# Scattering messages to their sorted place and rebuilding the destination-to-source pass of a four-layer graph network on one Trainium2 core

## Chip, cores, metric

One Trainium2 chip, one of its cores. The metric is device time in microseconds (us), median of several executions of the whole kernel; lower is better. The engines are TensorE (PE), VectorE (DVE), ScalarE (ACT), GpSimd (POOL) and SyncE (SP). They run side by side and are ordered by semaphores alone.

## What is computed

A graph has N = 100,000 nodes with 64 features and E = 50,000 edges, sorted by destination. The node table goes through four residual layers; the change is in the first, a directed PNA convolution that is run in both directions:

```python
m    = einsum('etf,tfg->etg', [x[recv], x[send]], preW) + preb   # a message per edge
mean, mn, mx, std = segment mean / min / max / std of m over recv
amp  = log(deg + 1) / AVG_LOG
out  = [x, agg, agg * amp, agg / amp] @ postW + postb            # agg = [mean, mn, mx, std]
y_s2d = _pna(x, dst, src, ...)     # aggregated at the destinations: the edges come sorted
y_d2s = _pna(x, src, dst, ...)     # aggregated at the sources: needs the edges sorted by source
```

The three layers after it (a graph convolution, an edge-message layer, a two-step graph attention) are untouched.

## The kernel before

The edges are padded to 98 batches (`S.B`) of 512 (`BS`), each batch as four tiles (`TB`) of 128 partitions. The program is a row of passes, each a block of its own: its queues are drained and a barrier stands before the next. Those around the change are, in order of time:

1. `norm_count_pass` normalises the node table into `h0` and counts the edges' source keys; it also fills `keys.rows`, a (key, 0, slot, 0) record per edge.
2. `s2d_sort_pass` does two jobs per batch. It gathers both end nodes of each edge (POOL, eight indirect DMAs, L1407), turns them on PE, forms messages, scans them by destination on DVE and scatters the aggregated rows (four indirect DMAs, L1414). Beside that it finds each edge's rank in the order of sources, and POOL scatters the 16-byte record to `rows_b` at that rank (`place`, four indirect DMAs, L1422). The other direction's messages, computed on PE as `p_b`, are copied by ACT to `back` (L1574) and stored by SP in edge order to `msgs` (L1459). POOL works four batches (`LAG`) behind its gathers. All loops are unrolled.
3. `prepare_order` ("order_b") loads `rows_b` three times (shifted by one record, L423), marks where a source's run begins and ends, counts degrees, and turns slots, ends and counts for use by partition.
4. `pna_pass` for `d2s` is the part that is replaced. Per batch POOL gathers 512 message rows from `msgs` by slot (four indirect DMAs, L697) into the single buffer `ends`; PE turns them into `p_m` (L757); ACT makes `msg`, `pair` and `pen` (L784 to L796); DVE does two scans and the mean (L824 to L830), ACT the square (L802), DVE the variance (L834, L835), ACT the root (L804), PE the products `p_o` (L765, L766), DVE twelve small operations that combine them into `rows` (L846 to L850), and POOL scatters `rows` to `agg_b` (four indirect DMAs, L705). `ends`, `msg`, `pair`, `pen`, `p_m`, `p_o` and `rows` have one buffer each. PE's order is messages of batch g, then products of batch g-1.

`pna_out_pass` follows and reads `agg_a` and `agg_b`.

Of the kernel before, what the change touches and what calls it, by code (L numbers as in the profile page):

```python
# [19 lines left out]
P = 128  # L20
D = 64
TB = 4
BS = TB * P
# [10 lines left out]
DAW = D + 1  # L34
ZW = 2 * CJ * DAW // TB
# [614 lines left out]
def pna_pass(nc, S, K, side, table, index, gather_fields, end_field, flags, counts, aggregates, other=None):  # L650
# [3 lines left out]
    n = side.name  # L654
    per = len(gather_fields)
    with Stage(nc) as c:
        def sb(x, shape, dt=F32):
            return c.enter_context(nc.sbuf_tensor(f"{n}_{x}", shape, dt))

# [3 lines left out]
        def sem(x):  # L663
            return c.counter(f"{n}_{x}")

        ends = sb("ends", [P, TB, per, D])
        fl, pen = [sb(f"fl{u}", [P, 2, BS]) for u in range(2)], sb("pen", [P, BS])
        ht = sb("ht", [P, BS])
        msg, pair = sb("msg", [P, BS]), sb("pair", [P, BS])
        sums = sb("sums", [P, BS])  # L670
        tops, agg = ([sb(f"{x}{u}", [P, BS]) for u in range(2)] for x in ("tops", "agg"))
        square = sb("square", [P, BS])
        last_sum, last_top, sign = sb("last_sum", [P, 1]), sb("last_top", [P, 1]), sb("sign", [P, 1])
        back = sb("back", [P, TB, D])
        part = sb("part", [P, D])
        rows = sb("rows", [P, TB, DAW])
        p_t, p_m, p_b = ps("p_t", [P, BS]), ps("p_m", [P, BS]), ps("p_b", [P, TB, D])
        p_o = ps("p_o", [P, 2, 2, 256])

        gathered = [sem(f"gathered{k}") for k in range(TB)]  # L680
        flags_in = [sem(f"flags_in{u}") for u in range(2)]
        turned, scattered, ht_made, m_ready, x_made, b_ready, b_taken, \
            b_stored, pen_made, mean_made, square_made, var_made, std_made, out_ready, rows_made, own, init = (
                sem(x) for x in (
                    "turned", "scattered", "ht_made", "m_ready", "x_made",
                    "b_ready", "b_taken", "b_stored", "pen_made", "mean_made", "square_made",
                    "var_made", "std_made", "out_ready", "rows_made", "own", "init"))

        with nc.Block() as block:
            @block.gpsimd  # L690
            def _(pool):
                def gather(g):
                    for k in range(TB):
                        after(pool, turned, (g - 1) * TB + k + 1)
                        pool.nop(nofuse=True)
                        for j, f in enumerate(gather_fields):
                            pool.indirect_dma_start(  # L697
                                ends[:, k, j, :], None, table, slots_of(index, f, g, k)
                            ).then_inc(gathered[k], 16)

                def scatter(h):
                    for k in range(TB):
                        pool.wait_ge(rows_made, h * TB + k + 1)
                        pool.nop(nofuse=True)
                        pool.indirect_dma_start(aggregates, slots_of(index, end_field, h, k),  # L705
                                                rows[:, k, :], None, bounds_check=S.NP - 1, oob_is_err=False
                                                ).then_inc(scattered, 16)

                for g in range(S.B):
                    gather(g)  # L710
                    if g >= 2:
                        scatter(g - 2)
                scatter(S.B - 2)
                scatter(S.B - 1)
                for k in range(TB):
                    pool.wait_ge(gathered[k], 16 * per * S.B)
                pool.wait_ge(scattered, 16 * TB * S.B)

            @block.sync
            def _(sp):  # L720
                def body(g, u, m):
                    if not (isinstance(g, int) and g < 2):
                        sp.wait_ge(mean_made, g - 1)
                    sp.dma_start(fl[u][:, :, :], flags[0:2, bass.ds(g * BS, BS)].partition_broadcast(P)
                                 ).then_inc(flags_in[u], 16)
                    if other:
                        ready(sp, b_taken, g)
                        sp.dma_start(other[1][bass.ds(g * BS, BS), :].rearrange("(k p) f -> p k f", p=P),
                                     back[:, :, :]).then_inc(b_stored, 16)

                skewed(sp, S.B // 2, body, nothing)
                if other:
                    sp.wait_ge(b_stored, 16 * S.B)

            @block.tensor
            def _(pe):
                def messages(g, u, m):
                    if other:
                        before(pe, ht_made, g)
# [8 lines left out]
                        for k in range(TB):  # L748
                            ins = pe.matmul(p_b[:, k, :], ht[:, k * P:(k + 1) * P], other[0].pre[:, 0:D],
                                            start=True, stop=True)  # L750
# [2800 lines left out]
```

## Time and profile before

| | |
|---|---|
| median of 3 executions | 11714.21 us (11702.63 to 11715.26) |
| the profiled execution, its own time | 11707.38 us |
| its span in the trace | 11705.6 us |
| mean granted TensorE clock over the span | 0.714 of full speed |
| busy: PE 7377, weight loads 5501, DVE 7452, ACT 3199, POOL 6877 us | of 11705.6 us |
| `s2d_sort_pass` | 626 to about 2756 us of the span |
| "order_b" | about 2770 to 2803 us |
| `d2s` pass | 2803 to about 4008 us |

The profile is one execution, recorded instruction by instruction. "Busy" is time in which an engine runs an instruction; the DMA instructions of POOL count as busy while POOL writes their descriptors. "Idle before" is the time an engine stood still ahead of an instruction, with the event that released it; "issue" means that it waited for nothing that the profile shows.

### The profile page before, as it was taken

Reading aid. Unit: us, or ns where it says so; the run is one execution under the profiler, and the core shown is the slowest. Engines: PE = TensorE matmul, PEld = TensorE weight load, DVE = VectorE, ACT = ScalarE, POOL = GpSimd, SP = SyncE. Lnnn points to the kernel's source line nnn. Section 1 sums busy time; section 2 is a strip of 40 time slices with the busy share of each in tenths; the row PEclk is TensorE's granted clock in tenths of the full one; section 3 lists DMA queues with packets and bytes.
Section 4 is the critical chain, followed back from the end, with each engine's and each line's share of the span. In section 5 each row is a group of like instructions: output and inputs, shape, how many; then the busy total and the mean of one; then the engine's idle time right before and its main releaser. Section 6 shows DMA issues by size and latency. Waiting matters only on the chain. (4 is left out here: it accounts for less than half of the span.)

```text
span 11705.6 us, 129137 instructions
## 1 busy us (share of the span) xinstructions
PE 7377.2 (63%) x34406; PEld 5501.1 (47%) x34406; DVE 7451.7 (64%) x18794; ACT 3198.8 (27%) x5974; POOL 6877.4 (59%) x6374
## 2 busy tenths in 40 slices
PE   3556666664555575333465555557888888887776
PEld 2445555553444454222353222225666666665665
DVE  6978888886666685222694333335676777776665
ACT  0122222222333342000121000004776333332111
POOL 0067777775777403777206777772111777776777
PEclk8677777776666797555566666666777999996555
DMA  5333432222222384111342222222333223222222
GB/s 196 112 117 120 124 112 73 75 71 61 63 63 63 121 303 168 31 33 34 120 173 60 33 33 34 33 33 88 133 133 130 65 68 71 69 71 66 73 75 67
DMA packets 740797, 1043.53 MB, mean 89 GB/s; under 512 B 296013, under 2 KB 435324, under 8 KB 732885
## 3 DMA queue, kind: packets, MB, share of 16 engines
q1 hardware_dynamic: 431188, 598.10, 16.6%
q0 software_dynamic: 251408, 208.17, 8.9%
q10 hardware_dynamic: 57600, 230.22, 4.9%
q8 instruction: 259, 4.24, 0.2%
q14 instruction: 342, 2.79, 0.1%
HBM read 625.43 MB, written 436.10 MB: 91 GB/s over the span
## 5 line engine op out<-in xcount | busy, mean ns | idle before, releaser
L1512 PE MATMUL s2d_p_row<-s2d_at,s2d_hot_turned 128*128 128x208 f16 x3136 | 553.6, 366 | 772.0 <-DVE s2d_found L1676 771.4
L1407 POOL DMA_INDIRECT s2d_ends<-h,index_a x784 | 805.9, 1028 | 238.8 <-issue 238.8
L1884 POOL DMA_INDIRECT m_got<-ends,index_a x784 | 751.2, 958 | 238.8 <-issue 218.4
L1512 PEld LDWEIGHTS s2d_p_row<-s2d_at,s2d_hot_turned 128*128 128x128 f16 x3136 | 420.5, 140 | 879.6 <-issue 446.2
L1315 POOL DMA_INDIRECT gcn_got<-scaled,index_a x392 | 376.9, 961 | 678.1 <-POOLq L64 558.9
L1873 POOL DMA_INDIRECT base<-m_rows,m_target x392 | 656.9, 1676 | 124.2 <-issue 118.9
L1994 DVE TENSOR_TENSOR m_m<-m_p_m,m_got 128x64 f32<-128x64 f32 x98 | 22.0, 225 | 1035.1 <-DMA m_got<-ends,index_a 1035.1
L2301 POOL TENSOR_TENSOR v_hx<-v_x,weights_bias 128x1024 f32<-128x1024 f32 x50 | 119.7, 2395 | 931.1 <-DMA out_nodes<-v_ob 921.7
L1941 PE MATMUL m_p_o<-weights_sum_w,m_tot 16*128 16x64 f32 x784 | 187.1, 415 | 649.0 <-ACT m_tot L1968 649.0
L1933 PE MATMUL m_p_tot<-m_same,m_factors 128*16 128x512 f32 x784 | 563.3, 886 | 11.2 <-DVE m_factors L2026 10.3
L697 POOL DMA_INDIRECT d2s_ends<-msgs,index_b x392 | 456.8, 1165 | 164.5 <-issue 117.3
L1322 POOL DMA_INDIRECT gcn_delta<-gcn_rows,index_a x392 | 471.2, 1202 | 124.8 <-issue 119.6
L705 POOL DMA_INDIRECT agg_b<-d2s_rows,index_b x392 | 394.0, 1005 | 230.5 <-DVE d2s_rows L850 163.3
L1941 PEld LDWEIGHTS m_p_o<-weights_sum_w,m_tot 16*128 16x128 f32 x784 | 171.7, 318 | 742.0 <-issue 742.0
L1422 POOL DMA_INDIRECT rows_b<-keys_rows,s2d_rank x392 | 430.0, 1097 | 137.2 <-issue 111.3
L2561 POOL DMA_INDIRECT tx<-a_rows,index_a x392 | 422.3, 1077 | 142.2 <-issue 118.3
L1750 PE MATMUL gcn_p_t<-ident,gcn_got 128*64 128x128 f32 x392 | 153.7, 393 | 534.2 <-DMA gcn_got<-scaled,index_a 398.7
L2573 POOL DMA_INDIRECT a_pair<-hx,a_src_half x392 | 388.2, 990 | 150.8 <-issue 118.2
L3080 POOL DMA_INDIRECT b_got<-tx,index_a x392 | 389.5, 994 | 142.7 <-issue 118.9
L1414 POOL DMA_INDIRECT agg_a<-s2d_rows,index_a x392 | 401.7, 1025 | 119.5 <-issue 96.0
L1777 DVE TENSOR_TENSOR_SCAN gcn_sums<-gcn_fl,gcn_last,gcn_vals 64x512 f32<-64x512 f32 x98 | 125.1, 1277 | 543.7 <-ACT gcn_vals L1765 273.4
L3071 POOL DMA_INDIRECT out_nodes<-b_rows,index_a x392 | 400.6, 1022 | 119.5 <-issue 119.2
(515 smaller groups left out, 23593.2 us busy)
## 6 DMA issues: line engine op xcount, KB each, us to landing
hx<-v_hx ACTq DMA_DIRECT2D x50, 1152.0 KB
s2d_fl<-flags_a SPq DMA_DIRECT2D x98, 512.0 KB
d2s_fl<-flags_b SPq DMA_DIRECT2D x98, 512.0 KB
tx<-v_tx ACTq DMA_DIRECT2D x50, 528.0 KB, 2.7
agg_a<-zeros POOLq DMA_DIRECT2D x25, 1040.0 KB, 41.2
agg_b<-fill_b SPq DMA_DIRECT2D x25, 1040.0 KB
o_ga<-agg_a SPq DMA_DIRECT2D x50, 520.0 KB, 7.3
o_gb<-agg_b SPq DMA_DIRECT2D x50, 520.0 KB, 8.4
```

The costliest lines, as they stand in the source:

```text
L697: pool.indirect_dma_start(ends[:, k, j, :], None, table, slots_of(index, f, g, k)).then_inc(gathered[k], 16)
L705: pool.indirect_dma_start(aggregates, slots_of(index, end_field, h, k), rows[:, k, :], None, bounds_check=S.NP - 1, oob_is_err=False).then ...
L1322: pool.indirect_dma_start(self.target[0], slots_of(self.index, self.target[1], h, k), self.rows[:, k, :], None, bounds_check=S.NP - 1, oob ...
L1407: pool.indirect_dma_start(ends[g % NG][:, k, j, :], None, table, slots_of(index, j, g, k)).then_inc(gathered[g % NG][k], 16)
L1414: pool.indirect_dma_start(aggregates, slots_of(index, 2, h, k), rows[h % NR][:, k, :], None, bounds_check=S.NP - 1, oob_is_err=False).then ...
L1422: pool.indirect_dma_start(rows_out[:, :], bass.IndirectOffsetOnAxis(rank[h % NR][:, k:k + 1], 0), keys.rows[:, h, k, :], None).then_inc(pl ...
L1512: ins = pe.matmul(p_row[:, i, 0:S.HI], hot_turned[u][:, j, k * P:(k + 1) * P], at[u][:, w, j, :], start=(w == 0 and j == 0), stop=(w == 1 ...
L1873: pool.indirect_dma_start(node_rows, bass.IndirectOffsetOnAxis(target[h % NG][:, k:k + 1], 0), rows[h % 2][:, k, :], None, compute_op=ALU. ...
L1884: pool.indirect_dma_start(got[g % NG][:, k, j, :], None, ends, slots_of(index, 1 - j, g, k)).then_inc(gathered[g % NG], 16)
L1933: ins = pe.matmul(p_tot[0:MSG, :], factors[u][:, k, :], same[u][:, k, :], start=(k == 0), stop=(k == TB - 1))
L2561: pool.indirect_dma_start(tx, slots_of(index, 2, h, k), rows[h % NR][:, k, 0:NW2], None, bounds_check=S.NP - 1, oob_is_err=False).then_inc ...
L3071: pool.indirect_dma_start(out, slots_of(index, 2, h, k), rows[h % NR][:, k, :], None, bounds_check=S.NP - 1, oob_is_err=False).then_inc(sc ...
```

## The change

Messages go straight to their sorted place. In `s2d_sort_pass`, ACT copies `p_b` and the source key into one of six `back` buffers of 65 columns, and `place` scatters these 260-byte rows to `msgs` at their rank; the 16-byte records, SP's store and `keys.rows` go. `sorted_order` reads the keys out of the sorted `msgs` (all of it is loaded, in four pieces) and needs no slots. `d2s_pass` loads its batches in order through SP, with four `got` buffers and three each of `fl`, `pen`, `msg` and `pair`; PE turns a batch three ahead of its products; `p_m`, `p_o` and `part` are doubled; ACT does the scaling by degree (eight small activations), and DVE the sum of three parts in four operations for the whole batch; `rows` has four buffers.

```diff
 # s2d_sort_pass
                 def place(h):
                     pool.wait_ge(rank_made, h + 1)
+                    pool.wait_ge(b_taken, h + 1)
                     pool.nop(nofuse=True)
                     for k in range(TB):
-                        pool.indirect_dma_start(rows_out[:, :], bass.IndirectOffsetOnAxis(rank[h % NR][:, k:k + 1], 0),
-                                                keys.rows[:, h, k, :], None).then_inc(placed[h % NR], 16)
+                        pool.indirect_dma_start(msgs, bass.IndirectOffsetOnAxis(rank[h % NR][:, k:k + 1], 0),
+                                                back[h % NB][:, k, :], None).then_inc(placed[h % NR], 16)
...
-                    sp.wait_ge(b_taken, g + 1)
-                    sp.dma_start(msgs[where, :].rearrange("(k p) f -> p k f", p=P), back[u][:, :, :]
-                                 ).then_inc(b_stored[u], 16)
...
-                    if g >= 2:
-                        act.wait_ge(b_stored[u], 16 * (g // 2))
-                    act.copy(back[u][:, :, :], p_b[:, :, :]).then_inc(b_taken, 1)
+                    if g >= NB:
+                        act.wait_ge(placed[(g - NB) % NR], 16 * TB * ((g - NB) // NR + 1))
+                    act.copy(back[g % NB][:, :, D:DK], keys.src[:, g, :].unsqueeze(2))
+                    act.copy(back[g % NB][:, :, 0:D], p_b[:, :, :]).then_inc(b_taken, 1)
 # norm_count_pass
-                dve.tensor_copy(keys.rows[:, :, :, 0], src)
-                link(dve.memset(keys.rows[:, :, :, 1], 0))
-                link(dve.memset(keys.rows[:, :, :, 3], 0))
 # sorted_order, in place of prepare_order; piece is two buffers of [98, 128, 65] f32
+                for k in range(TB):
+                    if k >= 2:
+                        sp.wait_ge(keys_taken, k - 1)
+                    sp.dma_start(piece[k % 2][:, :, :], by_batch[:, k * P:(k + 1) * P, :]).then_inc(loaded[k % 2], 16)
...
+                for k in range(TB):
+                    dve.wait_ge(loaded[k % 2], 16 * (k // 2 + 1))
+                    dve.tensor_copy(key[:, k * P:(k + 1) * P], piece[k % 2][:, :, D]).then_inc(keys_taken, 1)
 # d2s_pass, in place of pna_pass; NG, NM, NR = 4, 3, 4
+                for h in range(B):                                    # POOL
+                    pool.wait_ge(rows_made, h + 1)
+                    pool.nop(nofuse=True)
+                    for k in range(TB):
+                        pool.indirect_dma_start(aggregates, bass.IndirectOffsetOnAxis(index[:, h, k:k + 1], 0),
+                                                rows[h % NR][:, k, :], None, bounds_check=S.NP - 1, oob_is_err=False
+                                                ).then_inc(scattered[h % NR], 16)
+                for g in range(B):                                    # SP
+                    r, v, where = g % NG, g % NM, slice(g * BS, (g + 1) * BS)
+                    if g >= NG:
+                        sp.wait_ge(turned, g - NG + 1)
+                    sp.dma_start(got[r][:, :, :], table[where, :].rearrange("(k p) f -> p k f", p=P)
+                                 ).then_inc(loaded[r], 16)
+                    if g >= NM:
+                        sp.wait_ge(mean_made, g - NM + 1)
+                        sp.wait_ge(pen_made, g - NM + 1)
+                    sp.dma_start(fl[v][:, :, :], flags[0:2, where].partition_broadcast(P)).then_inc(flags_in[v], 16)
+                for g in range(3):                                    # PE
+                    messages(g)
+                for g in range(B):
+                    if g + 3 < B:
+                        messages(g + 3)
+                    products(g)
+                def scaled(g):                                        # ACT
+                    u = g % 2
+                    act.wait_ge(out_ready, g + 1)
+                    if g >= 2:
+                        act.wait_ge(rows_made, g - 1)
+                    for j, by in enumerate((counts.amp, counts.ramp)):
+                        for k in range(TB):
+                            ins = act.activation(part[u][:, j, k, :], outs(u, j + 1)[:, k, :], ACT.Copy,
+                                                 scale=by[:, g, k:k + 1])
+                    ins.then_inc(part_made, 1)
+                for s in range(B + 2):
+                    if 1 <= s <= B:
+                        roots(s - 1)
+                    if s >= 2:
+                        scaled(s - 2)
+                    if s + 2 < B:
+                        take(s + 2)              # msg, both halves
+                    if s < B:
+                        squares(s)
+                    if s + 2 < B:
+                        take_pairs(s + 2)        # pair, both halves, and pen
+                def put(g):                                           # DVE
+                    dve.tensor_copy(rows[r][:, :, D:DAW], counts.cnt[:, g, :].unsqueeze(2))
+                    link(dve.tensor_tensor(rows[r][:, :, 0:D], outs(u, 0), part[u][:, 0, :, :], ALU.add))
+                    link(dve.tensor_tensor(rows[r][:, :, 0:D], rows[r][:, :, 0:D], part[u][:, 1, :, :], ALU.add))
+                    dve.tensor_tensor(rows[r][:, :, 0:D], rows[r][:, :, 0:D],
+                                      side.minus0[:, :].unsqueeze(1).to_broadcast([P, TB, D]), ALU.add).then_inc(rows_made, 1)
+                for s in range(B + 2):
+                    if s < B:
+                        scans(s)
+                    if s >= 2:
+                        put(s - 2)
+                    if s < B:
+                        variance(s)
```

## Rows read from the trace of the kernel before

**Rows 1.** Busy time by engine in four stretches of the span (columns in the first line).

```profile
core 0: us, PE busy (x) PEld busy (x) DVE busy (x) ACT busy (x) POOL busy (x), PEclk, DMA share, GB/s
...
158.00:626.00 468.00, 246.92 (x1509) 207.03 (x1510) 436.12 (x1107) 61.29 (x97) 0.77 (x4) 0.68 0.41 153
626.00:2756.00 2130.00, 1331.57 (x7648) 1109.44 (x7646) 1733.87 (x5097) 540.68 (x882) 1635.13 (x1567) 0.76 0.33 97
...
2802.00:4008.00 1206.00, 619.28 (x1960) 505.32 (x1960) 758.38 (x1965) 453.01 (x687) 850.81 (x784) 0.64 0.20 62
...
4008.00:4540.00 532.00, 403.15 (x2552) 307.89 (x2552) 449.33 (x540) 218.90 (x390) 0.00 (x0) 0.97 0.83 293
```

**Rows 2.** Groups by line and form, POOL's indirect DMAs: busy, mean ns, idle.

```profile
L1407 POOL DMA_INDIRECT s2d_ends<-h,index_a x784 | 805.9, 1028 | 238.8 <-issue 238.8
...
L1873 POOL DMA_INDIRECT base<-m_rows,m_target x392 | 656.9, 1676 | 124.2 <-issue 118.9 <-ACT m_rows L1974 2.9 <-DVE m_target L2017 2.4
...
L697 POOL DMA_INDIRECT d2s_ends<-msgs,index_b x392 | 456.8, 1165 | 164.5 <-issue 117.3 <-DVE d2s_sign L815 44.2 <-DVE d2s_rows L850 1.5
...
L1422 POOL DMA_INDIRECT rows_b<-keys_rows,s2d_rank x392 | 430.0, 1097 | 137.2 <-issue 111.3 <-DVE s2d_rank L1683 18.3 <-PE s2d_p_t L1476 7.6
...
L1414 POOL DMA_INDIRECT agg_a<-s2d_rows,index_a x392 | 401.7, 1025 | 119.5 <-issue 96.0 <-DVE s2d_rank L1683 23.5
...
L705 POOL DMA_INDIRECT agg_b<-d2s_rows,index_b x392 | 394.0, 1005 | 230.5 <-DVE d2s_rows L850 163.3 <-issue 67.2
```

**Rows 3.** Waits in the d2s stretch, 2802 to 4008 us, longest in total first.

```profile
PE d2s_p_m L757 <- DMA d2s_ends<-msgs,index_b: 430.8, 290, 11.4
ACT d2s_square L802 <- DVE d2s_agg L830: 362.3, 98, 3.7
...
DVE d2s_sums L824 <- ACT d2s_pen L796: 238.6, 96, 10.7
```

**Rows 4.** Timeline of one batch of the d2s pass: start us, us, instruction.

```profile
3013.11 0.68 ACT L784 ACTIVATE d2s_msg<-d2s_p_m,d2s_bias 64x512 f32<-64x512 f32 x1 [2.54 <-PE d2s_p_m L757]
...
3015.90 0.63 ACT L796 ACTIVATE d2s_pen<-d2s_fl 128x512 f32<-128x512 f32 x1
...
3016.76 1.28 DVE L824 TENSOR_TENSOR_SCAN d2s_sums<-d2s_fl,d2s_last_sum,d2s_msg 128x512 f32<-128x512 f32 x1 [2.35 <-ACT d2s_pen L796]
...
3017.04 1.79 POOL L697 DMA_INDIRECT d2s_ends<-msgs,index_b  x1 [0.31 <-issue]
...
3019.53 0.68 DVE L830 TENSOR_TENSOR d2s_agg<-d2s_sums,d2s_fl 128x512 f32<-128x512 f32 x1
3020.24 0.63 ACT L802 ACTIVATE d2s_square<-d2s_agg 64x512 f32<-64x512 f32 x1 [3.71 <-DVE d2s_agg L830]
...
3020.90 0.69 DVE L834 TENSOR_TENSOR d2s_agg<-d2s_agg,d2s_square 64x512 f32<-64x512 f32 x1 [0.69 <-ACT d2s_square L802]
...
3022.08 0.17 DVE L839 COPY d2s_rows<-counts_b 128x4 f32 x1
3022.08 0.63 ACT L804 ACTIVATE d2s_agg<-d2s_agg 64x512 f32<-64x512 f32 x1 [1.21 <-DVE d2s_agg L835]
```

**Rows 5.** Groups by line and form, nearest to the operations that are new.

```profile
L1567 ACT ACTIVATE s2d_pair<-s2d_p_m,s2d_sbias,s2d_sign 128x512 f32<-128x512 f32 x98 | 76.2, 777 | 1.3
L1565 ACT ACTIVATE s2d_msg<-s2d_p_m,s2d_bias 64x512 f32<-64x512 f32 x98 | 66.8, 682 | 761.4 <-PE s2d_p_m L1483 761.4
...
L3179 ACT COPY b_carry<-b_p_a 128x65 f32<-128x65 f32 x294 | 60.3, 205 | 301.8 <-PE b_p_a L3151 301.8
```

**Rows 6.** The same grouping, DVE: a batch-wide operation of 256 columns from PSUM.

```profile
L2885 DVE TENSOR_TENSOR a_z<-a_p_a,a_rden 128x256 f32<-128x256 f32 x392 | 166.3, 424 | 14.7 <-DVE a_rden L2882 1.4
```

**Rows 7.** Timeline of order_b: its first load and its first operation on DVE.

```profile
2770.26 0.34 SPq L423 DMA_DIRECT2D order_b_cur<-rows_b  x1
...
2781.89 0.61 DVE L437 CAST order_b_key<-order_b_cur 98x512 f32<-98x512 int32 x1 [34.15 <-DMA order_b_nxt<-rows_b]
```

**Rows 8.** An instruction that writes keys_rows: ns min/median/max, first and last start.

```profile
L1051 DVE COPY keys_rows<-index_a x1: 705/705/705, 138.7 to 138.7; 128x392 int32<-128x392 int32 x1
```

More of the change, by code:

```diff
@@ L656, in pna_pass, with d2s_pass @@
+def d2s_pass(nc, S, K, side, table, index, flags, counts, aggregates):
+    n = "d2s"
+    B, NG, NM, NR = S.B, 4, 3, 4
     with Stage(nc) as c:
@@ L658, in sb, with many, two @@
             return c.enter_context(nc.sbuf_tensor(f"{n}_{x}", shape, dt))
+        def many(x, shape, count):
+            return [sb(f"{x}{u}", shape) for u in range(count)]
+        def two(x, shape):
+            return many(x, shape, 2)
         def ps(x, shape):
@@ L674, in pna_pass @@
[L674 to L687, printed above, removed]
+        got = [sb(f"got{r}", [P, TB, DK]) for r in range(NG)]
@@ new lines, in d2s_pass @@
+        fl, pen = many("fl", [P, 2, BS], NM), many("pen", [P, BS], NM)
+        msg, pair = many("msg", [P, BS], NM), many("pair", [P, BS], NM)
+        sums, tops, agg = sb("sums", [P, BS]), two("tops", [P, BS]), two("agg", [P, BS])
+        square = sb("square", [P, BS])
+        last_sum, last_top = sb("last_sum", [P, 1]), sb("last_top", [P, 1])
+        part = two("part", [P, 2, TB, D])
+        rows = [sb(f"rows{r}", [P, TB, DAW]) for r in range(NR)]
+        p_m = [ps(f"p_m{u}", [P, BS]) for u in range(2)]
@@ L701, in scatter @@
[L701 to L710, printed above, removed]
-                    if g >= 2:
-                        scatter(g - 2)
@@ L719, in _ @@
+                for r in range(NR):
+                    pool.wait_ge(scattered[r], 16 * TB * len(range(r, B, NR)))
             @block.sync
             def _(sp):
[L721 to L729, printed above, removed]
@@ L806, in _, with take, take_pairs @@
-                skewed(act, S.B // 2, body, nothing)
+                def take(g):
+                    u, v = g % 2, g % NM
+                    act.wait_ge(turned, g + 1)
+                    if g >= NM:
+                        act.wait_ge(mean_made, g - NM + 1)
+                    act.activation(msg[v][0:D, :], p_m[u][0:D, :], ACT.Identity, bias=side.bias[0:D, 0:1])
+                    act.activation(msg[v][D:P, :], p_m[u][0:D, :], ACT.Square, bias=side.bias[0:D, 0:1])
+                def take_pairs(g):
+                    u, v = g % 2, g % NM
+                    act.activation(pair[v][0:D, :], p_m[u][0:D, :], ACT.Identity, bias=side.bias[0:D, 0:1])
+                    act.activation(pair[v][D:P, :], p_m[u][0:D, :], ACT.Identity, bias=side.nbias[:, 0:1], scale=-1.0
+                                   ).then_inc(x_made, 1)
+                    act.wait_ge(flags_in[v], 16 * (g // NM + 1))
+                    act.activation(pen[v][:, :], fl[v][:, 0, :], ACT.Copy, bias=-BIG, scale=BIG).then_inc(pen_made, 1)
@@ new lines, in _ @@
+                act.wait_ge(init, 1)
+                for g in range(2):
+                    take(g)
+                    take_pairs(g)
+                for s in range(B + 2):
[9 more added lines that the diff above has]
+                        take_pairs(s + 2)
@@ L808, in _ @@
             @block.vector
             def _(dve):
[L810 to L824 removed]
+                link = Chain(dve, own).link
@@ L1367, in s2d_sort_pass @@
         last_sum, last_top, sign = sb("last_sum", [P, 1]), sb("last_top", [P, 1]), sb("sign", [P, 1])
-        back, part = two("back", [P, TB, D]), sb("part", [P, D])
+        back, part = [sb(f"back{r}", [P, TB, DK]) for r in range(NB)], sb("part", [P, D])
         rows = [sb(f"rows{r}", [P, TB, DAW]) for r in range(NR)]
```

303 lines of the change are left out of this document (151 added, 152 removed).

## The prediction

> **What bounds the kernel now.** I read the busy time by stretch first [rows 1], because the passes are separated by barriers and each has its own limit. Three of the four stretches shown are touched: the sort pass (2130 us), "order_b" after it, and the d2s pass (1206 us). `pna_out_pass` (532 us) serves only as a rate.
>
> In the sort pass the reader should add up POOL's queue [rows 2]. Busy and issue time of its three kinds of DMA are 805.9 + 238.8, 430.0 + 137.2 and 401.7 + 119.5, together 2133 us, which is the whole stretch; only 49 us of that (18.3, 7.6 and 23.5) is waiting for others. So POOL's sixteen indirect DMAs per batch set this pass, whatever DVE (1734 us busy) does. Rows 1 say 1635 us for POOL because the 0.3 us between two DMAs is not counted as busy.
>
> The d2s pass takes 1206 / 98 = 12.3 us per batch. No engine fills it: DVE is busy 758 us, ACT 453, PE 619 [rows 1]. POOL's queue comes nearest: (456.8 + 117.3 + 394.0 + 67.2) / 98 = 10.6 us per batch, and the rest of it is waiting for rows [rows 2]. The waits [rows 3] show the chain it is in: PE waits 431 us for gathers into the one `ends` buffer, DVE 239 us for ACT's `pen`, ACT 362 us for DVE's mean. Gather, turn, message, scan, square, root and product stand one behind another, with single buffers between.
>
> **The change, part by part: the d2s pass.** It removes the gathers and the single buffers, so the pace should become the sum of the busiest engine. I form that sum for each, start to start, from one batch [rows 4].
>
> ACT: `msg` and `pair`, four operations, from 3013.11 to 3015.90, 2.79 us. `pen`, square and root at 0.63 us each, with the 0.02 us that lies between ends and starts, 1.95. That is 4.74 us and it stays. New are eight scalings of 128x64 out of PSUM with a scale per partition. The trace has none. Nearest is a plain copy of 65 columns out of PSUM, 0.205 us, and a scale per partition costs 0.777 against 0.682, 0.095 us more [rows 5]; so 0.30, with the gap 0.31, and eight are 2.48. From below: 0.205 + 0.01, 1.72 for eight. From above: the step from a copy to an activation costs a second 0.095, 0.405 with the gap, 3.24 for eight. I take 2.48, since both parts of it are measured. ACT: 7.22 us, between 6.46 and 7.98.
>
> DVE: scans and mean run from 3016.76 to 3019.53 + 0.68, 3.45 us; the variance from 3020.90 to 3022.08, 1.18 us [rows 4]. Instead of twelve small operations there are a copy (0.17) and three of 128x256, for which a row says 0.424 [rows 6]: 1.4 with their gaps. Together 6.2 us.
>
> PE: the same matmuls, 619.28 / 98 = 6.3 us at a mean granted clock of 0.64 [rows 1]; more densely issued, the clock is more likely to rise than to fall. POOL: four scatters of 1.005 + 0.30 [rows 2], 5.2 us. SP: 512 KB of flags and 133 KB of rows per batch, with 133 KB of scattered rows, 778 KB in 7.3 us or 107 GB/s, where `pna_out_pass` moves 293 [rows 1].
>
> Does the order allow ACT's sum? In step s, ACT does the root of s-1, scalings of s-2, `msg` of s+2, square of s, `pair` and `pen` of s+2. The square starts 0.65 + 2.48 + 1.40 = 4.5 us into the step. The variance of s follows it (0.65 + 1.18) and is there at 6.4, before the next step's root at 7.2. DVE's scans of s may start after the variance of s-1, 0.8 us before the step; the mean is ready at 2.7, well before 4.5. `put` needs the scalings at 3.1 and ends at 4.6, before the square is done at 5.2. Products of s-2 have a whole period. SP issues `fl` of batch g behind the mean of g-3, and ACT needs it about 10 us later; queued behind it is only the next batch's `got`, which PE needs later still. So the slack on DVE is 0.8 us, and I add 0.1 us for hand-overs: 7.3 us per batch. Filling (a load, two batches of ACT's first half, a scan) and draining (root, products, scalings, `put`, four scatters and their landing) I put at 31 us, from the same durations. The pass: 98 x 7.3 + 31 = 746 us in place of 1206, **-460**.
>
> **"order_b".** The new pass loads all of `msgs`, 98 x 512 x 65 x 4 bytes = 13.05 MB, in place of three times 0.80 MB. Before, 11.63 us pass from the first load to the first operation that needs them [rows 7]; at 293 GB/s [rows 1], 2.41 MB are 8.2 us, which leaves 3.4 us of fixed time. 13.05 MB are 44.5, so 48 us, 36 more. Bounds: 2.41 MB / 11.63 us is 207 GB/s, giving 63 us (+51); with the DMA share of 0.83 at 293 GB/s [rows 1] filled up, 353 GB/s and 40 us (+29). I take +36. The four strided key copies run under the loads, and three casts of 0.61 us fall away: **+34**.
>
> **The sort pass.** The number of POOL's DMAs is the same. `place` now moves 260 bytes per row and not 16. The scatter of 260-byte rows costs 1025 ns, the old `place` 1097 [rows 2], so length isn't seen in POOL's time, and I cost it at nothing. Below: 392 x (1097 - 1025) = -28 us. Above: the dearest scatter in this trace, into `base`, has 1676 ns, which would be 392 x 0.579 = +227 us. The added wait for `b_taken` stands in front of `place`, with the batch's scatter and the next gathers queued behind; it is for a batch four behind, whose `back` was written before its rank was found. ACT's extra copy of four columns lies inside its wait for the mean, for which the d2s pass has the row (362 us in 98 batches [rows 3]) and the sort pass the same operations; without that cover it would be about 0.2 us a batch, 20 us. SP's store of 128 KB per batch goes, 125 KB more go through POOL's queue: even. The limit on `back` (six buffers) waits for a scatter of two batches ago. **0**.
>
> **`norm_count_pass`.** A copy of 0.705 us [rows 8] and two smaller memsets leave DVE, which is busy 436 of 468 us there [rows 1]: **-2**.
>
> **Sum.** -460 + 34 + 0 - 2 = -428. The profiled execution took 11707.4 us, so 11279; the median of the runs is 6.8 us above it, so 11286 us.
>
> **Where POOL and DVE meet.** A DMA of POOL that starts under a scan takes 1.79 us [rows 4], against a mean of 1.005 for the scatters, which mostly run beside DVE's small operations. In the new pass any scatter can fall under a scan. If each of the four did, POOL would need 4 x (1.79 + 0.31) = 8.4 us a batch and set the pace. The Trainium skill, "SBUF — State Buffer", section "SBUF: two separate sides", states that VectorE and GpSimd share one port pair as an exclusive lock, taken by a VectorE operation with two SBUF inputs against a GpSimd one that reads SBUF. By that rule, the scans, the mean, the variance and two of the three sums each hold a scatter back. The trace agrees on the scans. I expect a part of this and not the whole, because a scatter waits only for what is left of the operation it meets.
>
> **The rivals.**
> - A, forecast: ACT sets 7.3 us. Its own range is 6.9 to 7.98 us with the rest as above, 11245 to 11355. Chance 0.5.
> - B, cheap scalings: ACT at 6.46 us, just above DVE's 6.2; 98 x 6.46 + 31 = 664, so 11204 us. For it: only the plain copy's row. Against it: ACT's four operations follow at 0.70 us each, not below their duration of 0.68 [rows 4]. Chance 0.2. The Trainium skill, "ScalarE: Activation LUTs", section "What ACT_TABLE_LOAD costs", states that back-to-back activations overlap by about 93 ns, which would make B true; the 0.70 us above do not agree with it.
> - C, POOL's descriptors wait for DVE: 8.4 us, 98 x 8.4 + 31 = 854, so 11394 us. For it: the 1.79. Against it: it takes four collisions in each batch. Chance 0.2.
> - D, the long rows cost POOL time in the sort pass, up to +227: 11513 us. For it: POOL has no slack there. Against it: the 1025 ns. Chance 0.07.
> - E, slower than before: the same mechanism further on. Random 260-byte writes back up in the sort pass until POOL cannot issue. It decides at 428 / 392 = 1.09 us more per `place`, 2.19 us each; at 2.4 us the time is 11286 + 511 = 11797. Nothing here reaches that. Chance 0.01.
> - F, the d2s pass isn't shortened: SP's queue, in which `got` stands behind `fl`, takes the place of the gathers, and 12.3 us stay. Then only the loading remains, 11748 us. Against it: the 107 GB/s. Chance 0.02.
>
> **How the numbers follow.** The time is A's, 11286. B and C are taken in whole, D and beyond are left out: 11195 to 11400. A measurement of this kernel can tell about 0.2% (23 us) from no change. A to D hold 0.97, of which I give 0.01 to no change (a price between D's and E's): faster 0.96, same 0.01; E and F are slower, 0.03.
>
> **What would show it.** Right: the d2s stretch about 746 us, ACT busy nearly throughout, no wait of PE for a load, scalings near 0.30 us; 48 us from the first load of order_b to its first comparison; the sort pass at 2130 us with `place` near 1.03 to 1.10. B shows as scalings that follow at 0.21, C as scatters near 1.8 us with DVE waiting for `scattered`, D and E as a longer `place`, F as PE waiting for `got`. I'd be wrong most likely in the scalings, or in a hand-over between ACT, DVE and PE that my step leaves too little slack.

## The result, and the profile after

The changed kernel takes 11156.11 us (median of 4 executions, 11147.47 to 11159.19), the kernel before took 11708.42 beside it (11702.13 to 11715.26): a ratio of 0.9531, 95% interval 0.9517 to 0.9545. It is 552 us faster, where 428 were forecast, and lies below the range (11195 to 11400). The profiled execution took 11159.19 us with a span of 11157.6.

Where the spans differ, in us:

| stretch | before | after | change | forecast |
|---|---|---|---|---|
| up to the start of "order_b" | 2770.3 | 2766.4 | -3.9 | -2 |
| "order_b" | 32.7 | 73.1 | +40.4 | +34 |
| d2s pass | 1207.6 | 643.7 | -563.9 | -460 |
| everything behind it | 7695.0 | 7674.4 | -20.6 | 0 |

The same view by stretch as [rows 1], of the changed kernel: the sort pass, the load of order_b, the d2s pass, and 500 us out of its middle.

```profile
core 0: us, PE busy (x) PEld busy (x) DVE busy (x) ACT busy (x) POOL busy (x), PEclk, DMA share, GB/s
...
624.00:2752.00 2128.00, 1324.17 (x7647) 1103.57 (x7645) 1731.52 (x5097) 550.09 (x980) 1634.08 (x1565) 0.76 0.31 96
2766.00:2822.00 56.00, 0.00 (x0) 0.00 (x0) 1.38 (x7) 1.28 (x1) 0.00 (x0) 0.50 0.79 233
2839.00:3483.00 644.00, 397.16 (x1960) 361.56 (x1960) 572.84 (x1080) 600.70 (x1471) 420.82 (x392) 0.85 0.44 117
2900.00:3400.00 500.00, 321.32 (x1610) 293.86 (x1610) 468.93 (x883) 490.11 (x1207) 346.54 (x322) 0.88 0.46 123
```

Three things are to be seen here. The sort pass is as long as it was (2128 against 2130). In the middle of the d2s pass ACT is busy 98% of the time and DVE 94%: an engine now sets the pace, and a second stands right behind it. And TensorE's granted clock rose from 0.64 to 0.85 over the pass (0.88 in its middle), and the same matmuls, once 619 us, take 397. In both traces a record of a 128x192 matmul has a median of 527 ns at the clock's lower level, 0.50, and of 326 ns at 1.00; 86% of them started at 0.50 before, 27% do now.

The new groups by line, answering to [rows 2] and [rows 5]:

```profile
L1510 POOL DMA_INDIRECT msgs<-s2d_back,s2d_rank x392 | 427.7, 1091 | 136.4 <-issue 115.9 <-DVE s2d_rank L1762 17.2 <-PE s2d_p_t L1554 3.0
...
L886 ACT ACTIVATE d2s_part<-d2s_p_o,counts_b 128x64 f32<-128x64 f32 x784 | 171.6, 330 | 3.8 <-PE d2s_p_o L842 1.5
...
L877 ACT ACTIVATE d2s_agg<-d2s_agg 64x512 f32<-64x512 f32 x98 | 61.4, 627 | 6.3 <-DVE d2s_agg L930 4.0
```

`place` costs 1091 ns with 260 bytes a row, as with 16 before (1097). The scalings show a contradiction that decides the case: 784 of them at a mean of 330 ns would be 258.7 us, but ACT was busy with them for 171.6. One batch in order of time resolves it (start, duration, both in us; it answers to [rows 4]):

```profile
3104.21 1.28 DVE L917 TENSOR_TENSOR_SCAN d2s_sums<-d2s_fl,d2s_last_sum,d2s_msg 128x512 f32<-128x512 f32 x1
...
3105.05 1.75 ACT L886 ACTIVATE d2s_part<-d2s_p_o,counts_b 128x64 f32<-128x64 f32 x8
3105.08 0.30 PEld L841 LDWEIGHTS d2s_p_o<-d2s_mean_std,d2s_agg 128*128 128x128 f32 x2 [1.51 <-ACT d2s_agg L877]
...
3105.34 0.98 POOL L805 DMA_INDIRECT agg_b<-d2s_rows,index_b  x1 [0.30 <-issue]
...
3106.64 0.69 ACT L859 ACTIVATE d2s_msg<-d2s_p_m,d2s_bias 64x512 f32<-64x512 f32 x1
...
3107.35 0.68 ACT L860 ACTIVATE d2s_msg<-d2s_p_m,d2s_bias 64x512 f32<-64x512 f32 x1
...
3107.93 0.61 ACT L872 ACTIVATE d2s_square<-d2s_agg 64x512 f32<-64x512 f32 x1
...
3108.57 0.68 ACT L864 ACTIVATE d2s_pair<-d2s_p_m,d2s_bias 64x512 f32<-64x512 f32 x1
...
3109.27 0.68 ACT L865 ACTIVATE d2s_pair<-d2s_p_m,d2s_nbias 64x512 f32<-64x512 f32 x1
...
3109.97 0.63 ACT L868 ACTIVATE d2s_pen<-d2s_fl 128x512 f32<-128x512 f32 x1
...
3110.32 1.28 DVE L917 TENSOR_TENSOR_SCAN d2s_sums<-d2s_fl,d2s_last_sum,d2s_msg 128x512 f32<-128x512 f32 x1
3110.63 0.63 ACT L877 ACTIVATE d2s_agg<-d2s_agg 64x512 f32<-64x512 f32 x1
3111.28 1.75 ACT L886 ACTIVATE d2s_part<-d2s_p_o,counts_b 128x64 f32<-128x64 f32 x8
```

The next instruction starts 1.59 us after the first of eight scalings: 0.199 us each, start to start, though each is 0.33 long. They overlap, and the `msg` behind them starts 0.16 us before the last one's end (3105.05 + 1.75 = 3106.80). ACT's row has no waits in it and repeats after 6.23 us; DVE's scans in this batch repeat after 6.11.

For all runs below, "batch" is the distance from the first to the last start of the first scan, divided by 97: 12.07 us before ((3985.2 - 2814.0) / 97), 6.26 after ((3453.3 - 2846.5) / 97). Waits of the pass, longest first, answering to [rows 3] (total, times, longest, in us), and under them the one of order_b:

```profile
PE d2s_p_o L841 <- ACT d2s_agg L877: 218.8, 88, 5.3
...
DVE d2s_sums L917 <- ACT d2s_pen L868: 14.4, 11, 6.9
PE d2s_p_m L831 <- DMA d2s_got<-msgs: 12.8, 4, 7.8
ACT d2s_msg L859 <- PE d2s_p_m L831: 8.2, 2, 7.5
...
DVE d2s_sums L917 <- PE d2s_p_o L842: 1.8, 1, 1.8
ACT d2s_part L886 <- PE d2s_p_o L842: 1.5, 2, 1.2
...
DVE order_b_key L706 <- DMA order_b_piece<-msgs: 53.6, 4, 14.4
```

PE's wait for gathers was 430.8 us and is 12.8 for loads. PE now waits for ACT's root. That costs nothing, since ACT and DVE in their turn wait for PE for 11.5 us of the whole pass (8.2, 1.8 and 1.5).

### The profile page after: what moved, and what is told of

It reads as the page before. It is cut to its first block and busy times, and to the rows that moved or that the text cites. A ratio compares the mean times of both kernels' runs of the same rounds, so it can differ in the third digit from the quotient of the medians.

```text
span 11157.6 us, 124785 instructions
## 1 busy us (share of the span) xinstructions
PE 7116.6 (64%) x34402; PEld 5334.3 (48%) x34402; DVE 7264.1 (65%) x17910; ACT 3357.8 (30%) x6856; POOL 6425.7 (58%) x5980
## 5 line engine op out<-in xcount | busy, mean ns | idle before, releaser
L805 POOL DMA_INDIRECT agg_b<-d2s_rows,index_b x392 | 420.8, 1074 | 297.9 <-DVE d2s_rows L940 200.3
L1510 POOL DMA_INDIRECT msgs<-s2d_back,s2d_rank x392 | 427.7, 1091 | 136.4 <-issue 115.9
L3159 POOL DMA_INDIRECT b_got<-tx,index_a x392 | 389.1, 993 | 142.6 <-issue 118.8
L2422 PEld LDWEIGHTS v_p_o<-weights_conv,v_g 128*128 128x128 f32 x3200 | 434.0, 221 | 65.1 <-issue 63.7
```

The lines of the kernel that those rows point to most:

```text
L805: pool.indirect_dma_start(aggregates, bass.IndirectOffsetOnAxis(index[:, h, k:k + 1], 0), rows[h % NR][:, k, :], None, bounds_check=S.NP - ...
L1510: pool.indirect_dma_start(msgs, bass.IndirectOffsetOnAxis(rank[h % NR][:, k:k + 1], 0), back[h % NB][:, k, :], None).then_inc(placed[h % N ...
L2422: ins = pe.matmul(p_o[q][:, i * NW2:(i + 1) * NW2], g[f][q][v][:, i * P:(i + 1) * P], W.conv2[:, f, :], start=(f == 0), stop=(f == HALVES ...
```

## Experiments

Changes in kernel time are given against the changed kernel as the difference of the two ratios to the kernel before, times 11708 us. They are uncertain by 20 to 40 us; the batch in the trace is the finer measure, and 98 times its change agrees with them within 18 us in every run.

**Do the scalings overlap, and is that the miss?** `e1_linked`:

```diff
-                            ins = act.activation(part[u][:, j, k, :], outs(u, j + 1)[:, k, :], ACT.Copy,
-                                                 scale=by[:, g, k:k + 1])
-                    ins.then_inc(part_made, 1)
+                            act.activation(part[u][:, j, k, :], outs(u, j + 1)[:, k, :], ACT.Copy,
+                                           scale=by[:, g, k:k + 1]).then_inc(part_made, 1)
+                            act.wait_ge(part_made, g * 2 * TB + j * TB + k + 1)
```

> ACT waits for each of the eight scalings to end before it starts the next; nothing else changes. Theory (the failed term is that consecutive short activations start about 0.205 us apart although each is recorded at 0.328): the eight then take 8 x 0.33 or more instead of 1.75 us, ACT's batch grows from 6.23 to 7.1 to 7.6 us, the destination-to-source pass from 644 to 730 to 780 us, the kernel from 11156 to 11245 to 11290. That is the forecast I had made. Rival (the pass is set by something else, DVE or POOL, and the scalings are cheap only in the records): pass within 10 us of 644, kernel within 20 us of 11156.

11262.98 us (2 executions; ratio 0.9633, 0.9605 to 0.9661); batch 7.39 us. ACT's row of one batch:

```profile
3102.90 2.74 ACT L886 ACTIVATE d2s_part<-d2s_p_o,counts_b 128x64 f32<-128x64 f32 x8
3105.67 0.68 ACT L859 ACTIVATE d2s_msg<-d2s_p_m,d2s_bias 64x512 f32<-64x512 f32 x1
```

Eight now take 2.77 us, 0.346 each, where they took 1.59: 1.18 us more, and the batch is 1.13 longer. That the batch is now the forecast's 7.3 us to within 0.1 is in part luck: the eight cost 0.29 more than the 2.48 forecast, and ACT's other terms 0.2 less than forecast.

**The price from the other side.** `e4_scaled_twice`:

```diff
+                    for to in (spare[u], part[u]):
+                        for j, by in enumerate((counts.amp, counts.ramp)):
+                            for k in range(TB):
+                                ins = act.activation(to[:, j, k, :], outs(u, j + 1)[:, k, :], ACT.Copy,
+                                                     scale=by[:, g, k:k + 1])
```

> Each of the eight scalings of a batch is issued twice, once into spare tiles that nobody reads. Theory (ACT sets the batch, and a scaling costs it 0.205 us): 8 x 0.205 = 1.65 us more in each of 98 batches, so 160 to 175 us: pass about 810, kernel about 11320. If a scaling costs ACT its recorded 0.31 to 0.33 us: 2.5 us more, 245 us, kernel about 11400. If ACT does not set the batch (DVE at 6.11 us of 6.2 does): the first 0.1 us is hidden and the rest shows, so this alone parts the two prices of a scaling and not ACT from DVE.

11297.88 us (0.9663, 0.9635 to 0.9691), batch 7.79: 1.53 us more for eight more, 0.19 each. The price by the records (2.5 us) is ruled out; the 0.205 expected was slightly high.

**How much slack has DVE?** `e5_dve_more` adds one operation to DVE:

```diff
+                    link(dve.tensor_tensor(spare[:, :, :], part[u][:, 1, :, :], part[u][:, 0, :, :], ALU.add))
```

> VectorE adds two halves of the scaled products once more in each batch, into a spare tile: some 0.43 us of DVE work, no other engine touched. Theory (ACT at 6.2 us sets the batch with DVE 0.1 us behind it): DVE's batch becomes 6.55 us and takes over, so +0.3 to 0.4 us a batch, 30 to 42 us in all, pass about 680. Rival (DVE has the 0.8 us of slack that the forecast gave it): nothing, pass 644. Rival (DVE alone sets the batch already): +0.43 to 0.5 us a batch, 42 to 50 us.

11189.80 us (0.9571, 0.9543 to 0.9598), batch 6.59: +0.33 us for an operation that is 0.42 us long in the trace. DVE had 0.1 us of slack, so the two engines all but set the pace together.

**The other division of work.** `e10_scaled_on_dve` drops `scaled` and `part_made`, and DVE does for each 128 edges

```diff
+                        link(dve.scalar_tensor_tensor(part[u][:, 0, k, :], outs(u, 1)[:, k, :], counts.amp[:, g, k:k + 1],
+                                                      side.minus0[:, :], ALU.mult, ALU.add))
+                        link(dve.scalar_tensor_tensor(part[u][:, 0, k, :], outs(u, 2)[:, k, :], counts.ramp[:, g, k:k + 1],
+                                                      part[u][:, 0, k, :], ALU.mult, ALU.add))
+                        ins = dve.tensor_tensor(rows[r][:, k, 0:D], outs(u, 0)[:, k, :], part[u][:, 0, k, :], ALU.add)
```

> The scaled sums go back from ACT to VectorE, as two multiply-and-add operations for each 128 edges and an add for each 128 edges (twelve small operations instead of ACT's eight and two wide adds, and the subtraction of the empty row folded in). ACT loses 1.75 us a batch, DVE gains 12 operations of some 0.2 to 0.31 us and loses three of 0.42. Theory (no matter how fast ACT is, DVE then sets the batch): DVE 6.1 - 1.3 + 2.4 to 3.7 = 7.2 to 8.5 us a batch, pass 720 to 850, kernel 11230 to 11370. Rival (ACT was the bound with DVE far behind): pass below 644.

11304.68 us (0.9668, 0.9649 to 0.9687), batch 7.94. Moving the scalings to ACT, with the sums for a whole batch that this allows on DVE, is worth 1.68 us a batch, 165 us in all.

**The order on PE.** `e2_two_ahead`:

```diff
-                for g in range(3):
+                for g in range(2):
                     messages(g)
                 for g in range(B):
-                    if g + 3 < B:
-                        messages(g + 3)
+                    if g + 2 < B:
+                        messages(g + 2)
                     products(g)
```

> TensorE turns the messages two batches ahead of its products instead of three; all else as in the changed kernel. Theory (the third batch is what keeps ACT's take from standing behind the products, which wait for ACT's own root of that batch): ACT meets a wait for the turned messages in each batch, and the batch grows by 0.5 to 4 us: pass 700 to 1030 us. Rival (PE's instructions are so short that their order does not matter, the gain is the scatter alone): pass within 10 us of 644.

11526.82 us (0.9859, 0.9830 to 0.9887), batch 10.17. One index gives back 384 us. The circle in the timeline of this kernel:

```profile
3204.80 1.01 PE L841 MATMUL d2s_p_o<-d2s_mean_std,d2s_agg 128*128 128x192 f32 x2 [4.69 <-ACT d2s_agg L877]
...
3209.75 0.60 PE L831 MATMUL d2s_p_m<-ident,d2s_got 128*64 128x128 f32 x4
...
3210.39 0.68 ACT L859 ACTIVATE d2s_msg<-d2s_p_m,d2s_bias 64x512 f32<-64x512 f32 x1 [3.87 <-PE d2s_p_m L831]
```

ACT's `msg` waits for a turned batch that stands on PE behind products which waited for ACT's root; the products then need 5 us, as they run at the lower clock (0.50 from 3205 to 3207.5 us; mean 0.67 in the pass, against 0.88 in the changed kernel).

**Each half alone.** `e3_gathered` is the kernel before with the new pass, still gathering. POOL issues the gathers four batches ahead of its scatters, into six `got` buffers; against the new pass:

```diff
-                    sp.dma_start(got[r][:, :, :], table[where, :]...).then_inc(loaded[r], 16)
+                        for k in range(TB):
+                            pool.indirect_dma_start(got[g % NG][:, k, :], None, table, slots_of(index, 0, g, k)
+                                                    ).then_inc(loaded[g % NG], 16)
```

> The kernel before with the new structure of the pass alone (TensorE turning ahead, scalings on ACT, sums in two wide adds), but the messages still stored in edge order and gathered by POOL, four indirect DMAs a batch beside the four that scatter; no place loads and comparison as before. Theory (POOL's eight indirect DMAs a batch are the next bound once the structure is mended): 8 x 1.0 us and what they stand behind DVE, 10 to 11 us a batch, the pass about 1000 to 1090 us against 1207.6 before and 644 after, the kernel about 11530 to 11620. Rival (structure was all, gathers hide): pass about 650, kernel faster than the changed one by the 40 us of the order's longer load, about 11110. Rival (gathers were all): pass as before, about 1200, kernel about 11710.

11675.60 us (8 executions; 0.9988, 0.9978 to 0.9998), batch 11.90.

```profile
PE d2s_p_m L948 <- DMA d2s_got<-msgs,index_b: 550.7, 82, 9.0
ACT d2s_msg L976 <- PE d2s_p_m L948: 471.3, 83, 7.9
...
L919 POOL DMA_INDIRECT d2s_got<-msgs,index_b x389 | 426.4, 1096 | 118.5 <-issue 105.4 <-DVE d2s_rows L1057 13.1
L926 POOL DMA_INDIRECT agg_b<-d2s_rows,index_b x392 | 404.4, 1032 | 234.6 <-DVE d2s_rows L1057 120.1 <-issue 114.2 <-PE d2s_p_m L948 0.3
```

The forecast for it was some 100 us faster. PE waits for gathers longer than before (550.7 us in 1000 of the pass). Busy and issue time of POOL's eight DMAs are 426.4 + 105.4 + 404.4 + 114.2 = 1050 us of the 1190 from 2810 to 4000, or 10.7 us a batch, as was forecast; the rest, 133 us or 1.4 a batch, is waiting for `rows`, with the gathers queued behind. Gathers further ahead than four batches were not tried, but with eight DMAs of this price no order of them gets below 10.7. `e12_loads_alone` is the counterpart: the changed kernel with the old pass, now with two `ends` buffers, fed by

```diff
-                            pool.indirect_dma_start(
-                                ends[:, k, j, :], None, table, slots_of(index, f, g, k)
-                            ).then_inc(gathered[k], 16)
+                    sp.dma_start(ends[u][:, :, 0, :], table[bass.ds(g * BS, BS), :].rearrange("(k p) f -> p k f", p=P)
+                                 ).then_inc(gathered[u], 16)
```

> The counterpart of e3_gathered: messages scattered to their sorted place and loaded in order by SP, two batches ahead, but the pass otherwise as before (single buffers of turned messages, TensorE's order, sums of 128 edges at a time on VectorE). Before, TensorE waited 430.8 us for gathered rows. Theory (both halves are needed: the old chain through ACT, VectorE and TensorE is nearly as long as the wait it hides): batch 9 to 11.5 us, pass 900 to 1130, kernel 11410 to 11640; with e3's 16 us, the two halves together give far less than the 552 us of the whole. Rival (the wait for gathers was all): the batch falls by 4.4 us to 7.9 us or less, which VectorE's twelve small operations set (7.9 in e10), pass 770 to 790.

11545.11 us (0.9866, 0.9847 to 0.9886), batch 10.32. Its largest waits, in 450 us of the pass:

```profile
PE d2s_p_o L1049 <- DVE d2s_rows L1134: 228.9, 44, 9.0
...
ACT d2s_square L1086 <- DVE d2s_agg L1114: 189.5, 43, 7.4
```

With the gathers gone, the old order with its single buffers behind `ends` and twelve small operations on DVE keeps the batch at 10.3 (in the new order, the small operations make it 7.94, as e10 shows). The halves give 16 and 157 us, the second after paying for order_b's longer load; together 552.

**What limits order_b's load?** `e9_two_queues` lets SP issue pieces 0 and 2 and ACT pieces 1 and 3:

```diff
-                for k in range(TB):
+                for k in (0, 2):
...
+                for k in (1, 3):
+                    if k >= 2:
+                        act.wait_ge(keys_taken, k - 1)
+                    act.dma_start(piece[k % 2][:, :, :], by_batch[:, k * P:(k + 1) * P, :]).then_inc(loaded[k % 2], 16)
```

> The four 3.2 MB pieces that the order of the destination-to-source pass loads are issued by SP and ACT in turn instead of by SP alone. Theory (54.6 us at 233 GB/s are set by the packets of one queue): with two queues the load takes 28 to 45 us, the order 50 to 65 instead of 73, the kernel 10 to 25 us faster than the changed one. Rival (16 DMA engines at .79 of their time are the limit, whatever queue feeds them): order 70 to 74 us, no difference. Both have their pieces' buffers freed by VectorE as before.

11138.00 us (4 executions; 0.9525, 0.9509 to 0.9541), which can't be told from the changed kernel. The load is the same, 233 GB/s at a DMA share of 0.79, and DVE waits 54.0 us for it against 53.6. The theory of the queue falls; what holds the load at 233 GB/s stays open.

**Is there more in it?** If two engines set the pace together, both must lose work for the batch to shrink. `e6_pen_loaded` takes `pen` from ACT: order_b stores it once as a third row of flags.

```diff
-                    act.activation(pen[v][:, :], fl[v][:, 0, :], ACT.Copy, bias=-BIG, scale=BIG).then_inc(pen_made, 1)
...
-                    link(dve.tensor_tensor_scan(tops[u][:, :], pen[v][:, :], pair[v][:, :], last_top[:, 0:1],
+                    link(dve.tensor_tensor_scan(tops[u][:, :], fl[v][:, 2, :], pair[v][:, :], last_top[:, 0:1],
```

> The penalty row that ACT makes from the flags in each batch (128x512, 0.68 us) is stored once by the order and loaded with the flags, so ACT's batch falls from 6.23 to about 5.55 us and DVE's stays at 6.11. Theory (ACT and DVE both stand within 0.1 us of the batch): 0 to 0.1 us a batch and no more, pass 632 to 644, the kernel 0 to 12 us faster. Rival (ACT alone sets it): -0.65 us a batch, pass about 580, 64 us faster. Rival (the third row of the flags' broadcast delays the loads): slower.

11160.95 us (4 executions; 0.9527, 0.9511 to 0.9542), batch 6.17. The kernel's time can't be told from the changed one. Most of ACT's 0.66 us a batch became waiting for the variance (58.0 / 98 = 0.59):

```profile
L876 ACT ACTIVATE d2s_agg<-d2s_agg 64x512 f32<-64x512 f32 x98 | 61.4, 626 | 58.0 <-DVE d2s_agg L928 58.0
```

`e7_minus_on_pe` takes the subtraction of the empty row from DVE instead:

```diff
+                        pe.matmul(p_o[u][:, k // 2, k % 2, 0:D], K.ones[0:1, 0:P], side.minus0[0:1, :],
+                                  start=False, stop=False, skip_group_check=True)
...
-                    dve.tensor_tensor(rows[r][:, :, 0:D], rows[r][:, :, 0:D],
-                                      side.minus0[:, :].unsqueeze(1).to_broadcast([P, TB, D]), ALU.add).then_inc(rows_made, 1)
```

> The subtraction of the empty row is done by TensorE, by one more 1-row matmul for each 128 edges into the same sums, and VectorE loses one 128x256 add (0.42 us) of a batch: DVE 5.7 us, ACT as it was, 6.2. Theory (ACT 0.1 us ahead of DVE): the batch stays at ACT's time, kernel within 10 us of the changed one, or a little faster (to 15 us) by what ACT waits for DVE now. Rival (DVE alone sets the batch): -0.4 us a batch, 40 us faster.

`e8_both` is e6 and e7 together.

> Both: the penalty row loaded, the subtraction on TensorE. Theory (each of ACT and DVE hides the other's saving, so only both together pay): ACT 5.55, DVE 5.7 us, batch 5.6 to 5.8 instead of 6.2, pass about 590 to 600, the kernel 40 to 55 us faster than the changed one, 11100 to 11115, more than the sum of the two alone. Rival (POOL, PE or the clock is next): pass above 620.

11495.44 us (4 executions; 0.9815, 0.9799 to 0.9832) and 11490.11 us (4 executions; 0.9813, 0.9796 to 0.9829), batches 9.62 and 9.61: over 330 us slower than the changed kernel, and both expectations wrong. In e7, from 2900 to 3400 us (each float32 matmul stands as two records, so 416 are the four matmuls of 52 batches):

```profile
L844 PE MATMUL d2s_p_o<-d2s_max_min,d2s_tops 128*128 128x192 f32 x416 | 209.9, 608 | 0.0
L841 PE MATMUL d2s_p_o<-d2s_mean_std,d2s_agg 128*128 128x192 f32 x416 | 176.2, 527 | 0.0
L842 PE MATMUL d2s_p_o<-d2s_minus,ones 1*128 1x64 f32 x416 | 142.6, 444 | 0.0
...
2900.00:3400.00 500.00, 500.00 (x1456) 371.48 (x1455) 281.01 (x520) 322.43 (x780) 216.93 (x208) 0.50 0.27 80
```

PE is never idle and its clock stays at the lower level, 0.50. Either the added matmuls of one row keep it there, or any added matmul does. `e11_minus_full` is e8 with one argument pair changed:

```diff
-                        pe.matmul(p_o[u][:, k // 2, k % 2, 0:D], K.ones[0:1, 0:P], side.minus0[0:1, :],
+                        pe.matmul(p_o[u][:, k // 2, k % 2, 0:D], K.ident[:, :], side.minus0[:, :],
```

> As e8_both, but the empty row is subtracted by a matmul of 128 rows (the identity times the row repeated on all partitions) in place of one of 1 row. e7 and e8 showed a granted clock of 0.50 through the whole pass, with TensorE busy all the time, and a batch of 9.6 us. Theory (with the 1-row matmuls in the stream the clock stays at its lower level; all else of e8 holds): with 128 rows the clock goes to 0.8 or more, TensorE's batch takes 3.5 to 5 us, and the expectation of e8 comes true: batch 5.6 to 5.8 us, pass 590 to 600, 40 to 55 us faster than the changed kernel. Rival (it is the amount or the number of TensorE's instructions, not their rows): clock 0.50, pass about 980, as e8.

11098.92 us (4 executions, 11097.47 to 11111.64; 0.9485, 0.9469 to 0.9500), batch 5.71. In the same views:

```profile
L845 PE MATMUL d2s_p_o<-d2s_max_min,d2s_tops 128*128 128x192 f32 x708 | 192.7, 354 | 0.0
L842 PE MATMUL d2s_p_o<-d2s_mean_std,d2s_agg 128*128 128x192 f32 x706 | 181.6, 339 | 128.5 <-ACT d2s_agg L878 128.5
L843 PE MATMUL d2s_p_o<-d2s_minus,ident 128*128 128x64 f32 x706 | 116.8, 247 | 0.0
...
L807 POOL DMA_INDIRECT agg_b<-d2s_rows,index_b x354 | 386.9, 1093 | 114.9 <-issue 114.9
...
2900.00:3400.00 500.00, 370.40 (x2468) 341.78 (x2467) 478.77 (x886) 481.66 (x1232) 385.44 (x354) 1.00 0.60 179
```

The number of matmuls is that of e8 and the four added ones have 128 times its multiplications, and it takes 384 us less: the clock is 1.00. This version is 54 us faster than the changed kernel and beats both. e6 alone is worth nothing, and both together 54, which fits two engines that set the pace side by side. The other half of that is not shown: the subtraction off DVE alone ran only in e7, where the clock was 0.50 and PE set the pace, and not with 128 rows. The higher clock doesn't explain the 54 us, since in the changed kernel ACT and DVE wait for PE for only 11.5 us of the pass.

The rows show one thing more: POOL never stands still here. Its scatters are busy 386.9 us and issued in 114.9, together the whole 500, 5.7 us a batch. So POOL has caught up with ACT and DVE, and taking more work off those two would not be enough.

## Why the prediction was wrong

The steps are those of the prediction, in its order.

- **Gathers and single buffers go, and the sum of the busiest engine is the pace:** right. ACT is 98% busy; e1 and e4 move the batch by what they add to ACT (1.13 for 1.18 us, 1.53 for 1.56), and e5 by what it adds to DVE less 0.1.
- **Eight scalings at 0.31 us, 2.48 us a batch:** this is the step that failed. They take 1.59. The length was nearly right (0.30 forecast, 0.33 measured). Wrong was to put lengths end to end. I had judged overlap by `msg` and `pair`, 512 columns out of PSUM, which indeed follow at 0.70 with a length of 0.68; the short ones behave otherwise. The Trainium skill, "ScalarE: Activation LUTs", section "What ACT_TABLE_LOAD costs", gives the overlap as about 93 ns; by its figures the length of such an operation is, as an estimate, 186 + 0.833 x 64 + 93 = 332 ns. The trace agrees on the length (330) and shows 130 ns of overlap. I had set that rule aside by one row of another shape. Rival B, cheap scalings, was the right one; its 6.46 us a batch was still 0.2 too long, and its 11204 us 48 too high.
- **ACT's other operations, 4.74, and 0.1 of hand-overs:** 4.64 in the batch shown (6.23 - 1.59), since the square starts before the `msg` ahead of it ends (3107.93 against 3108.03), and 0.03 of waits (6.26 - 6.23). With the scalings: 0.89 + 0.10 + 0.07 = 1.06 us a batch, less the 0.02 that rounding to 7.3 had dropped, times 98: 102 us, the miss in the pass (746 against 643.7). Filling and draining were right: 643.7 - 98 x 6.256 = 31 us.
- **DVE 6.2 us, slack 0.8:** DVE's sum was right (6.11 in the batch shown). The slack went with ACT's shorter batch; e5 finds 0.1 left.
- **PE 6.3 at a clock of 0.64, "more likely to rise":** it rose to 0.85 over the pass. The prediction made nothing of it, and it mattered: in e7 and e8, where it is 0.50 throughout, PE sets the batch at 9.6 us. Of this the added matmuls are 142.6 / 52 = 2.7 us; so, as an estimate, PE would need 6.9 us for the changed kernel's own work at 0.50, more than ACT's 6.2.
- **order_b +34:** +40.4. I chose 293 GB/s; the load runs at 233, inside my bounds of 207 and 353.
- **Sort pass 0, norm pass -2:** -3.9 for both. Length of the rows isn't seen in POOL's time. Rivals D and E fall.
- **Rival C:** wrong in size, right in kind. The scatter that starts at 3105.34 under the first scan takes 0.98 us, the mean over the pass is 1.07 (1.005 before), and DVE never waits for `scattered`. A stall would have to be long in all four. Once ACT and DVE are faster, in e11, a mean of 1.09 is enough to bring POOL level with them.
- **Nothing behind the pass:** 20.6 us are gone there. In the fourteen traces of this study the time from the last scatter of `agg_b` to the end of the span lies between 7660 and 7701 us, with the kernel before at the upper end (7701.2) and the changed one at 7684.1, in code that is the same. I count it as scatter between executions, which isn't shown to be all of it.

The sum: -428 forecast, -103.9 in the pass (the 102, and 1.6 by which the old pass was longer than the 1206 that I read), +6.4 in order_b, -1.9 before it, -20.6 behind it, makes -548, as the spans differ.

## What to carry to other kernels

Once a chain is broken up, an engine's pace is the sum of start-to-start distances, and those are to be read from rows of the same shape: a short activation's length says little about what it costs. Ask for the second engine as well as the first; here ACT and DVE stood 0.1 us apart, so taking work off ACT alone was worth nothing and off both 54 us, and then POOL stood level with them. Running ahead and loading in order gave 16 and 157 us alone and 552 together, and the depth of the run-ahead (three and not two) was worth 384 of them.

## What the hardware showed that was not expected

- Activations of 128x64 out of PSUM are recorded at 0.33 us and follow at 0.20; with a semaphore wait between them at 0.346. Those of 64x512 follow at 0.70 with 0.68. A square of 512 columns in SBUF starts 0.10 before the end of the one ahead.
- With four float32 matmuls of one row in each batch, TensorE's granted clock stayed at 0.50 (1.2 GHz) for the whole pass, busy all the time; with 128 rows in their place it was at 1.00 (2.4 GHz) in the middle of the pass. The 128x192 matmuls took 527 to 608 ns and 339 to 354.
- A DMA of POOL that starts under a scan of DVE costs more, the more of the scan is left. Of the changed kernel's scatters, 63 start with under 0.2 us of a scan left and take 0.98 us (median), 8 with 0.6 to 0.8 left take 1.40; in the kernel before, 21 DMAs with 1.0 to 1.2 left take 1.84, as the 1.79 of [rows 4] with 1.00 left. So the price is about what is left of the scan less 0.2 to 0.3 us, and a start late in it costs nothing. The few that start in the first 0.1 us of a scan take 0.98 (5 in the kernel before). The Trainium skill, "SBUF — State Buffer", section "SBUF: two separate sides", states that a VectorE operation with two inputs in SBUF and a GpSimd one that reads SBUF lock each other out, the one that starts first going first for its whole length. The traces agree in that the DMA waits for the scan's end.
- 3.2 MB loads of 98 partitions with 33 KB each run at 233 GB/s from one queue or two, at a DMA share of 0.79.
